# Layer norm: even and odd statistics added by VectorE and finished by GpSimd, with one earlier scaling on ScalarE

**Profile.** The page is one execution under the profiler, slowest core; times in us unless marked ns, Lnnn a source line. Parts: engine busy times, 40 slices in busy tenths (PEclk is TensorE's granted clock), DMA queues, the critical chain, the costliest instruction groups (busy, mean ns, idle before and its releaser), DMA issues.

```text
span 447.5 us, 13563 instructions
## 1 busy us (share of the span) xinstructions
PE 407.5 (91%) x5585; PEld 320.7 (72%) x5585; DVE 378.9 (85%) x856; ACT 263.3 (59%) x424; POOL 102.9 (23%) x161
## 2 busy tenths in 40 slices
PE   8698898999998999899998999989997999999872
PEld 7487696967966697766976689766977667577531
DVE  1478899998899988998899988997989979998723
ACT  2285656665557565676558655675657655465242
POOL 0202010311014410351112610253112601044062
PEclk9898999999999999999999999999999999999987
DMA  6968459688867769868897859877686748961311
GB/s 185 244 205 206 126 156 255 195 231 207 241 185 227 193 168 261 224 192 226 224 222 205 223 150 280 195 229 204 178 237 203 216 106 217 232 159 50 96 47 47
DMA packets 83133, 85.56 MB, mean 191 GB/s; under 512 B 7808, under 2 KB 74880, under 8 KB 83072
## 3 DMA queue, kind: packets, MB, share of 16 engines
q1 hardware_dynamic: 82096, 84.24, 71.3%
q10 hardware_dynamic: 976, 0.46, 0.4%
HBM read 80.48 MB, written 4.19 MB: 189 GB/s over the span
## 4 chain that ended last, share of the span: by engine, by line
PE 49%; DVE 33%; issue 7%; ACT 7%; DMA 2%; POOL 1%; SPq 0%; DVEq 0%; ACTq 0%; POOLq 0%
PE bank_u L418 16%; PE h_ps L404 12%; DVE masked L801 8%; DVE p_t L811 6%; DVE adj_t L822 4%; PE s_ps L370 3%; PE s_ps L377 3%; PE s_ps L376 3%; DVE masked L795 3%; ACT score L576 2%; DVE stats L848 2%; PE bank_e L321 2%; PE s_ps L380 2%; DVE xp_t L834 2%; PE bank_e L351 2%
## 5 line engine op out<-in xcount | busy, mean ns | idle before, releaser
L580 ACT ACTIVATE masked<-masked,neg_max 128x1024 f32<-128x1024 f32 x64 | 73.6, 1150 | 77.7 <-DVE neg_max L801 77.7
L418 PE MATMUL bank_u<-adj_t,x 128*128 128x512 f32 x224 | 101.7, 601 | 4.6 <-ACT x L603 4.3
L801 DVE CUSTOM_DVE_ANT_0 masked<-score,masked 128x1024 f32<-128x1024 f32 x64 | 78.2, 1221 | 27.8 <-ACT score L576 27.1
L404 PE MATMUL h_ps<-x_rep,p_t 32*128 32x129 f32 x3072 | 97.8, 275 | 0.0
L404 PEld LDWEIGHTS h_ps<-x_rep,p_t 32*128 32x128 f32 x3072 | 90.9, 188 | 8.7 <-issue 7.3
L576 ACT ACTIVATE score<-s_ps 128x1024 f32<-128x1024 f32 x64 | 65.2, 1019 | 39.9 <-PE s_ps L380 26.8
L822 DVE STREAM_TRANSPOSE adj_t<-adj_quad 128x1024 f32<-128x1024 f32 x64 | 77.9, 1224 | 2.6 <-DMA adj_quad<-in_adj_dram 2.6
L811 DVE STREAM_TRANSPOSE p_t<-masked 128x1024 f32<-128x1024 f32 x64 | 78.1, 1220 | 0.9
L418 PEld LDWEIGHTS bank_u<-adj_t,x 128*128 128x128 f32 x224 | 41.5, 193 | 49.8 <-issue 44.0
L729 POOL TENSOR_SCALAR var_eps<-mv 128x4 f32<-128x4 f32 x32 | 10.2, 318 | 204.6 <-DVE mv L852 204.2
L723 POOL TENSOR_TENSOR rmag<-magsq,neg_half 128x4 f32<-128x4 f32 x16 | 20.9, 1334 | 126.5 <-DVE magsq L834 126.5
(11 more groups left out here) (101 smaller groups left out, 526.4 us busy)
## 6 DMA issues: line engine op xcount, KB each, us to landing
adj_nat<-in_adj_dram SPq DMA_DIRECT2D x64, 512.0 KB, 4.9
adj_quad<-in_adj_dram SPq DMA_DIRECT2D x256, 128.0 KB, 3.1
x_rep<-in_x_dram SPq DMA_DIRECT2D x68, 128.0 KB, 4.3
x_nat<-in_x_dram SPq DMA_DIRECT2D x30, 128.0 KB, 3.4
out_dram<-z SPq DMA_DIRECT2D x56, 64.0 KB, 1.8
out_dram<-x1b SPq DMA_DIRECT2D x6, 64.0 KB, 1.8
x_nat<-in_x_dram ACTq DMA_DIRECT2D x2, 128.0 KB, 3.5
b_sb<-in_L_gnn_bias_dram SPq DMA_DIRECT2D x2, 64.0 KB, 5.3
```

Source lines behind the costliest of these rows:

```text
L404: mm = pe.matmul(h_ps[:, a, 0:F + 1], p_t[group, half, (a + s) % Q * T + t, :], rows_x, start=(c == 0), stop=(c == C - 1))
L418: mm = pe.matmul(dst[:], x1[:, m, :], adj_t[:, (j * 2 + half) % RING, m, :], start=(m == 0), stop=(m == T - 1))
L580: nc.scalar.activation(masked[:, i % 2], masked[:, i % 2], ACT.Exp, scale=-1.0, bias=neg_max[:, j % 2, i:i + 1]).then_inc(exp_ready, 1)
L801: nc.vector.tensor_tensor_reduce(masked[:, i % 2], score[:, kept(i)], masked[:, i % 2], -1.0, TOP, ALU.add, ALU.min, neg_max[:, j % 2, i:i ...
```

**Starting point.**

| what | value |
|---|---|
| time, median of 3 runs | 448.48 us (448.34 to 448.5) |
| the profiled execution: its time, its span | 449.36 us, 447.5 us |
| mean granted TensorE clock | 0.982 |
| TensorE busy (matmul) | 407.5 us, 91% |
| VectorE busy | 378.9 us, 85% |
| ScalarE busy | 263.3 us, 59% |
| GpSimd busy | 102.9 us, 23% |
| chain that ended last | PE 49%, DVE 33%, issue 7%, ACT 7%, DMA 2%, POOL 1% |

**Task.**

```python
def _layernorm(x, axis=-1, eps=1e-05):
    m = jnp.mean(x, axis=axis, keepdims=True)
    v = jnp.var(x, axis=axis, keepdims=True)
    return (x - m) / jnp.sqrt(v + eps)

# attention layer: x [8,1024,128], adj [8,1024,1024]
Xp = jnp.einsum('bnf,fo->bno', x, W_a)
A = jnp.einsum('bno,bmo->bnm', Xp, Xp)
mag = jnp.linalg.norm(A, axis=2, keepdims=True)
A = A / (mag * jnp.swapaxes(mag, 1, 2))
e = jnp.where(A >= 0, A, -0.2 * A)
att = jax.nn.softmax(jnp.where(adj > 0, e, MASK_VAL), axis=2)
h = jax.nn.elu(jnp.einsum('bnm,bmf->bnf', att, x) + bias)
x = _layernorm(x + h)
# graph convolution
out = jnp.einsum('bnm,bmo->bno', adj, x @ weight) + bias
x = _layernorm(x + out)
```

**Modification.** The four aggregations of a half on VectorE become one addition that writes, for each tile, the sum of the even and odd means and the sum of the two other even and odd statistics. GpSimd turns the sums into the negative mean and the variance with epsilon, which takes three more operations, each behind a wait for the one before. On ScalarE the scaling of the first half of the next graph's rows (`scale_xp(j + 1, 0)`) moves from behind the fifth exponential (`i` = 4) and the copy after it to ahead of that exponential.

```diff
-        mv = sb("mv", [P, 2, T, 2])
+        sums = sb("sums", [P, 2, T, 2])
+        apart = sb("apart", [P, 2, T])
...
+                    if i == 4 and nxt:
+                        scale_xp(j + 1, 0)
                     if i == 3:
                         exp_of_h(j - 1, 1)
...
-                    if i in (4, 5) and nxt:
-                        scale_xp(j + 1, i - 4)
+                    if i == 5 and nxt:
+                        scale_xp(j + 1, 1)
...
                 pool.wait_ge(stat_ready[layer], j * 2 + (g + 1))
-                nc.gpsimd.tensor_scalar(var_eps[:, layer, tiles], mv[:, layer, tiles, 1], EPS, 1.0, ALU.add, ALU.mult
+                nc.gpsimd.tensor_scalar(neg_mean[:, layer, tiles], sums[:, layer, tiles, 0], -0.5, 0.0, ALU.mult, ALU.add
                                         ).then_inc(eps_ready[layer], 1)
-                nc.gpsimd.tensor_scalar(neg_mean[:, layer, tiles], mv[:, layer, tiles, 0], -1.0, 0.0, ALU.mult, ALU.add
+                nc.gpsimd.tensor_scalar(var_eps[:, layer, tiles], sums[:, layer, tiles, 1], 1.0 / F, EPS, ALU.mult, ALU.add
                                         ).then_inc(eps_ready[layer], 1)
-                pool.wait_ge(eps_ready[layer], (j * 2 + (g + 1)) * 2)
+                pool.wait_ge(eps_ready[layer], (j * 2 + g) * 5 + 2)
+                nc.gpsimd.tensor_tensor(apart[:, layer, tiles], stats[:, layer, tiles, 4], neg_mean[:, layer, tiles], ALU.add
+                                        ).then_inc(eps_ready[layer], 1)
+                pool.wait_ge(eps_ready[layer], (j * 2 + g) * 5 + 3)
+                nc.gpsimd.tensor_tensor(apart[:, layer, tiles], apart[:, layer, tiles], apart[:, layer, tiles], ALU.mult
+                                        ).then_inc(eps_ready[layer], 1)
+                pool.wait_ge(eps_ready[layer], (j * 2 + g) * 5 + 4)
+                nc.gpsimd.tensor_tensor(var_eps[:, layer, tiles], var_eps[:, layer, tiles], apart[:, layer, tiles], ALU.add
+                                        ).then_inc(eps_ready[layer], 1)
+                pool.wait_ge(eps_ready[layer], (j * 2 + (g + 1)) * 5)
                 nc.gpsimd.tensor_tensor(rstd[:, layer, tiles], var_eps[:, layer, tiles], neg_half[:, tiles], ALU.pow
                                         ).then_inc(rstd_ready[layer], 1)
...
-                for r in tiles:
-                    last = nc.vector.bn_aggr(mv[:, layer, r, :], stats[:, layer, r, :])
-                last.then_inc(stat_ready[layer], 1)
+
+                half = slice(g * HT, (g + 1) * HT)
+                nc.vector.tensor_tensor(sums[:, layer, half, :], stats[:, layer, half, 1:3], stats[:, layer, half, 4:6], ALU.add
+                                        ).then_inc(stat_ready[layer], 1)
```

**Outcome.** The edit cost 0.51% of the run time.

The changed kernel took 450.87 us (median of 22 runs, 449.49 to 453.17) beside 448.49 us for the kernel before in the same sessions (22 runs). The ratio is 1.0051, with a 95% interval of 1.0038 to 1.0065: it is slower by about 2.3 us. The forecast was 448.5 us, with a range of 447.1 to 449.8.

A forecast was written before the change was run, and what follows sets the result against it. In steady graphs VectorE's list bounds first, then TensorE; in graph 7 VectorE leads nearly throughout. The terms -1.4 - 0.7 + 1.2 + 1.1 = +0.2 us, or none measurable, gave 448.5 us, range 447.1 to 449.8.

The forecast's parts named there:

- a gain of 2.1 us: VectorE's replaced aggregations: -1.4 us in graphs 1 to 6 and -0.7 us in graph 7.
- a loss of 2.3 us: GpSimd's longer list: +1.2 us in graph 7 and +1.1 us in the tail.
- the term for graph 7: Graph 7: three aggregations off VectorE's chain, -0.7 us; ScalarE lacks slack for GpSimd's longer list, 0.7 plus 0.5 us back.
- The steady graphs: Graphs 1 to 6: one addition replaces four aggregations, TensorE's stretch starts some 0.24 us earlier each, about -1.4 us.
- Graph 1 gains the same: Graph 1, counted among graphs 1 to 6: TensorE's stretch starts some 0.24 us earlier; ScalarE has slack for GpSimd's list.
- The tail's two layer norms: Tail: two layer norms run one after the other through GpSimd, each 0.56 us longer, +1.1 us.
- The earlier scaling: ScalarE, waiting for the fifth maximum: sixth leaky activation starts about 0.2 us earlier, hidden by VectorE's list.
- The way to slower: Graph 7's second layer norms: added operations stretch beside VectorE, about 0.9 us each, 450.3 us; slower by over 0.2%: chance 0.23.

**Why the prediction was wrong.**

The forecast of no measurable difference set a gain of 2.1 us against a loss of 2.3 us. Apart from graph 1 and one wait in graph 7, both were placed right, and both were mis-sized: the gain that arrived was smaller, the loss larger. The measured outcome is +2.3 us (450.87 against 448.49). Its main cause is GpSimd's list, longer by three operations, wherever ScalarE waits for its result: with these three operations left out and all else of the change kept, the kernel took 444.40 us. With the new statistics only in graphs 2 to 6 it took 447.1 us, and with them everywhere else 450.75 us, beside 448.64 us for the kernel before. The step that failed most is the term for graph 7, forecast at +0.5 us and measured at +1.71; the second is graph 1, where ScalarE was given slack that it did not have (+0.45 us in place of -0.24).

- *The steady graphs start TensorE's stretch 0.24 us earlier each, as one small addition replaces four aggregations.* Right for graphs 2 to 6: 0.20 us each, 1.0 us in all, and the same when only those graphs had the change. ScalarE waits for the shift there too (three times in graph 5, 0.62 to 0.82 us), but these waits are hidden, as forecast.
- *Graph 1 gains the same.* Wrong. Up to the normalisation of its first half it gained 0.20 us, but the normalisation of its second half waited 1.70 us for the shift, and TensorE's aggregation stood right behind it; graph 1 came out 0.45 us longer. The prediction gave ScalarE slack in all of graphs 1 to 6, with rows of graph 5 alone. Before, the normalisation in graph 1 ran from 86.95 to 88.59 us, and TensorE's aggregation followed at 88.76: a slack of 0.17 us. Of the 1.70 us, 0.69 is there with the earlier scaling alone, which brings ScalarE to the wait sooner and costs nothing; VectorE's gain takes 0.2 off; the rest is GpSimd's list, 1.83 us before (84.72 to 86.55) and 3.05 after (85.36 to 88.41). The three steps make 0.82 of that, and the shift itself 0.39: it took 0.59 us in place of 0.20 beside VectorE's masking with the adjacency. ScalarE in the timeline of the kernel before

```profile
86.95 1.64 ACT L603 ACTIVATE x<-h,shift,rstd 128x128 f32<-128x128 f32 x4
```

and of the changed kernel, with the shift on GpSimd and the masking on VectorE:

```profile
85.72 1.02 ACT L577 ACTIVATE score<-s_ps 128x1024 f32<-128x1024 f32 x1
...
87.66 0.69 DVE L809 TENSOR_SCALAR masked<-adj_nat 128x1024 f32<-128x1024 f32 x1
87.82 0.59 POOL L751 TENSOR_TENSOR shift<-neg_mean,rstd 128x4 f32<-128x4 f32 x1
...
88.44 1.65 ACT L604 ACTIVATE x<-h,shift,rstd 128x128 f32<-128x128 f32 x4 [1.70 <-POOL shift L751]
```

- *Graph 7 gains 0.7 us on VectorE and loses 1.2 us on ScalarE.* This term failed most. The loss was taken as 0.7 us for the first half and 0.5 for the second. In the trace the lists of both halves, and the long addition between them, run one behind the other on GpSimd, so the second shift is late by 0.86 + 0.98 = 1.84 us, and ScalarE had 0.03 us between the old shift (407.28) and its normalisation (407.31) to hide it. There was one wait more that the prediction did not have: in the layer norm of the attention layer the shift came 1.20 us later behind its statistics, ScalarE waited 0.55 us for it, and VectorE 0.51 us for ScalarE. By then VectorE had gained 0.38 us; that gain was gone. With the three operations left out, graph 7 became 0.40 us shorter, where 0.7 was forecast; with them it became 1.71 us longer, so the lists cost 2.1 us there, where 1.2 was forecast. Net: +1.71 us where -0.7 + 1.2 = +0.5 was forecast.
- *The tail's two layer norms cost 0.56 us each, 1.1 us.* Right: from the start of the statistics to the normalisation they took 0.63 and 0.61 us more.
- *The earlier scaling fills a wait and is hidden.* Right: alone it gave 448.40 us, ratio 0.9998.
- *The way to slower: added operations stretched to about 1 us beside VectorE, 450.3 us.* The time came near, the mechanism was another. In graph 7 the three added operations took 0.20 us each; those that stretched there (1.05 and 1.20 us) were among the short operations that the list had before, and the old list had stretches of the same kind (1.06 and 1.87 us). In the attention layer's norms it was the shift that stretched, from 0.20 us to 0.59 in graph 1 and to 0.58 in graph 7. So a stretch added about 0.4 us in each of these, and the larger part of the loss was the number of dependent operations, at 0.27 us a step.

The sum by the trace: +0.45 (graph 1) - 1.01 (graphs 2 to 6) + 1.71 (graph 7) - 0.30 (the aggregation at the start of the tail) + 0.63 + 0.61 (tail) = +2.1 us, against +2.3 measured. The profiled executions differ by 2.4 us; the late start of the changed kernel's (+1.04 us) and its quicker last adjacency load (-0.76 us) are not in this sum. That it comes so near to the 2.3 us of the medians is in part luck: the two kernels that share the change between them, 447.1 and 450.75 us, add up to a loss of only 0.6 us, and how much of the rest is a late start in the other executions is open.

**What to carry to other kernels.**

Moving small arithmetic off a busy engine paid here only where the engine that took it had slack in its *result*; a low busy share did not help: GpSimd was 23% busy before, and each dependent step of 0.27 us still went onto the path in graph 1, graph 7 and the tail. Where two such lists and other work stand in one engine's order, add up all extensions ahead of the last consumer. Take slack from every stage that differs (first graph, last graph, tail), not from one steady stage; here the change restricted to the steady graphs is the faster kernel (447.1 us).

**What the runs showed of the hardware.**

- VectorE's addition of two strided halves of a tile took 0.17 us, but 1.34 us where it met GpSimd's 2.36 us addition `x1b`, and it ended with it:

```profile
404.37 1.34 DVE L867 TENSOR_TENSOR sums<-stats 128x8 f32<-128x8 f32 x1
```

  In the kernel before, four aggregations (404.01 to 404.39 us) ran beside the same long addition (402.13 to 404.50) in 0.38 us, as elsewhere. The Trainium skill, "SBUF — State Buffer", section "SBUF: two separate sides", says that a VectorE operation with two inputs in SBUF and a GpSimd operation that reads SBUF take a common port pair in turn, each for its whole instruction; the trace agrees, with these two durations. The wait cost nothing here: GpSimd, which needs the sums, was busy with `x1b` until 405.68, and VectorE's next maximum waited for a leaky activation that ended at 405.95.
- GpSimd's short operations took 0.19 to 0.20 us alone and stepped at 0.27 us whether or not each waited for the one before it. The chain of waits names VectorE's stretched addition as the releaser of GpSimd's second list, although GpSimd had itself been busy until 0.03 us before its end: a releaser's name has to be read together with what the engine itself was doing.
- In the two profiles in which the work reached the tail earliest, the tail's first aggregation of eight tiles took longer, 6.45 us (new statistics in graphs 2 to 6 only) and 6.75 us (three operations out) beside 5.11 to 5.40 in the others, at a mean granted clock of 0.86 and 0.87 from 400 us on beside 0.89 or 0.90. So some of a gain ahead of the tail was given back there in these executions; why was not tried. Both are among the slowest of their kernels (448.42 of 445.26 to 448.44 us, 447.74 of 444.20 to 447.74), so the other executions need not have given it back.
